# Routing and row dispatch inside the last graph layer, expert by expert rows and weights

## The chip, the cores and the metric

One Trainium2 chip, one NeuronCore. The core has the matrix engine TensorE (PE), VectorE (DVE), ScalarE (ACT), GpSimd (POOL) and SyncE (SP), each with its own instruction stream; they meet through semaphores, and DMA transfers are issued from SP, ACT and POOL. The metric is the time of one execution on the device in microseconds (us); a median of several executions is given. Times inside an execution are counted from the start of the profiled span.

## What is computed

The input is a table x of 6250 rows (nodes) of 256 numbers and 200,000 edges (src, dst). Cut to what matters here:

```python
xn = layernorm(x)
# graph part, three layers; deg = number of edges into a node, at least 1
for i in range(3):
    agg = segment_sum(h[src], dst, 6250) / deg
    z = agg @ Wl[i] + b[i] + h @ Wr[i]
    z = batchnorm_i(z)                 # fixed statistics
    if i != 2: z = relu(z)
    h = z + h
x = x + h + mix(xn)                    # mix: linear attention, summed into x_mix early on
# mixture of experts: 16 experts, 2 per row
xn = layernorm(x)
logits = xn @ gate_w + gate_b          # 6250 x 16
topk_vals, topk_idx = top_k(logits, 2)
topk_w = softmax(topk_vals)
y_e = relu(xn @ w1[e] + b1[e]) @ w2[e] + b2[e]
y = xn + sum over the two chosen e of topk_w * y_e
x = x + layernorm(y) * gamma + beta
```

All of it is float32. The chosen experts differ from row to row, so the rows have to be sorted by expert before the expert matmuls.

## The kernel before

The rows lie in 49 tiles of 128 (48 full ones and a last one of 106 rows). The kernel runs in stages, each a block that ends with a barrier of all engines: sort the edges; build a dense matrix of edge counts; three graph layers; router; dispatch; experts; combine.

**Counts and layers.** The aggregation is a matmul with the counts matrix, which lies in HBM (150 MB) and is read once per layer. It is cut into 12 chunks of 512 destination columns (four row tiles) and a last one for the 49th tile. A chunk of 49 source tiles is loaded in `BATCHES` = 12 batches of four tiles (`batch_tiles`, L61; the last batch has five), 1 MB each, through four slots of SBUF (`load`, L1041, on SP). In `build_stage` (L861) the same batches are stored: ScalarE copies a bucket out of PSUM (L957) and a zero into it (L960), and issues a store (L952) after each batch. Build also zeroes the table `slot_rows` of dispatched rows on SP (L887).

In `gnn_layer` (L1007) TensorE multiplies the high and the low part of h with the counts (`products`, L1081; L1078 for the last chunk). Between the batches it works on the four tiles of the chunk before: it transposes a tile of h (`flip`, L1089), which ScalarE copies out (L1167), and multiplies the tile and its aggregate with the two weight matrices (`project`, L1104 and L1108). That stands behind the batches 0, 1, 3, 5 and 7 of the next chunk. VectorE copies the sums (L1220) and finishes a tile with three operations (`finish`, L1250, L1251, L1257). The work of the last tile stands behind the last chunk: last rows transposed (L1147), a project, a finish.

**Router and dispatch.** `router_stage` (L1294) loads x_mix (L1332, L1334), gate_w and gate_b, and begins the load of all w1 (L1338) on SP; adds x_mix to h, takes the moments of all 49 tiles, has GpSimd raise them to the power −1/2 in one operation (`power`, L858), normalises tile by tile, transposes on TensorE (L1349), multiplies with gate_w (L1356), picks the two best experts with VectorE over all tiles at once, and ranks the rows of an expert with two matmuls against a triangle and a matrix of ones (L1371, L1372). From the counts it works out how many rows each expert has, rounds them up to whole tiles of 128, and gives each row its two places in a table of at most 113 tiles. `dispatch_stage` (L1480) loads all w2 (L1492), b_all (L1493) and b_rows (L1494) on SP, normalises each tile once more (L1502) and scatters it to the table with two indirect DMAs from GpSimd (L1516).

**Experts and combine.** `expert_stage` (L1524) waits for all weights, and then runs over the 113 tiles: row load on SP (L1556, L1563), transpose (L1585), matmul with w1 of the tile's expert, relu, transpose, matmul with w2, store (L1566). `combine_stage` (L1693) gathers the two results of each row, mixes and normalises them: bn_stats L1796, bn_aggr L1797, a small operation L1798, a power on GpSimd (L858).

What sets the order is the program text of each engine; a helper `four_steps` writes a loop as peeled steps and a hardware loop of four.

## Time and profile before

The median of three runs is 4459.38 us (4457.94 to 4460.94). The profiled execution took 4457.04 us, its span 4455.3 us. From the profile cut at the stages' ends:

| stage | us | TensorE busy | VectorE busy | ScalarE busy | GpSimd busy | TensorE clock |
|---|---|---|---|---|---|---|
| sort 0 to 661 | 661 | 362 | 552 | 123 | 129 | 0.73 |
| build 661 to 1496 | 835 | 580 | 750 | 644 | 0 | 0.97 |
| layer 0 1496 to 2180 | 684 | 662 | 518 | 41 | 0 | 0.98 |
| layer 1 2180 to 2831 | 651 | 645 | 98 | 41 | 0 | 0.99 |
| layer 2 2831 to 3485 | 654 | 644 | 100 | 41 | 0 | 0.99 |
| router 3485 to 3633 | 148 | 61 | 95 | 18 | 9 | 0.51 |
| dispatch 3633 to 3775 | 142 | 0 | 25 | 0 | 96 | 0.50 |
| experts 3775 to 4251 | 476 | 468 | 195 | 113 | 0 | 0.99 |
| combine 4251 to 4455 | 204 | 0 | 139 | 54 | 163 | 0.50 |

Where one engine's busy time is near the length of its stage, that engine holds the stage. Where none is, the stage is a chain of steps that wait for each other. The clock is the granted clock as a share of full speed: 1.0 is 2.4 GHz and 0.5 is 1.2 GHz. A busy time of matmuls contains overlaps of pipelined instructions, so the distance between two starts says more than their durations.

### The profile page before, as it was taken

The numbers are of one execution on the slowest core, as the hardware profiler recorded it, in microseconds if no ns is written. First come the engines' busy times: TensorE is split into PE (matmuls) and PEld (weight loads), VectorE is DVE, ScalarE is ACT, GpSimd is POOL, SyncE is SP. The second block draws the span as 40 slices with busy tenths as digits, with TensorE's granted clock in tenths as the row PEclk, the third lists the DMA queues.
The fourth block names the chain that finished last, engine by engine and source line by source line (L and its number), as shares of the span: only waits on it lengthen the run. The fifth ranks groups of instructions, "written<-read, shape, count | busy, mean of one in ns | idle before, by whom it ended". The sixth has DMA issues, their size and how long they took to land. (4 is left out here: it accounts for less than half of the span.)

```text
span 4455.3 us, 64529 instructions
## 1 busy us (share of the span) xinstructions
PE 3421.9 (77%) x14936; PEld 2553.9 (57%) x14938; DVE 2472.1 (55%) x6037; ACT 1073.4 (24%) x2364; POOL 396.3 (9%) x380
## 2 busy tenths in 40 slices
PE   1879327777666699999899999999999520999910
PEld 0555214444333488888788888788888420666600
DVE  7987889999987677777611111311111451444466
ACT  0421003479999300000000000000000100222222
POOL 1530010000000000000000000000000025000077
PEclk6987559999999799999999999999999655999955
DMA  2001014245556577767577677677777432222222
GB/s 87 1 1 43 15 50 177 115 193 240 245 245 249 197 242 243 244 235 245 212 245 249 242 248 244 236 243 242 248 243 242 160 130 85 63 64 64 64 92 90
DMA packets 197068, 754.25 MB, mean 169 GB/s; under 512 B 22742, under 2 KB 105969, under 8 KB 123123
## 3 DMA queue, kind: packets, MB, share of 16 engines
q1 hardware_dynamic: 163764, 568.99, 37.3%
q10 hardware_dynamic: 22464, 157.36, 8.5%
q0 software_dynamic: 10752, 26.81, 1.8%
q8 instruction: 46, 0.75, 0.1%
q14 instruction: 42, 0.34, 0.0%
HBM read 539.62 MB, written 213.45 MB: 169 GB/s over the span
## 5 line engine op out<-in xcount | busy, mean ns | idle before, releaser
L1081 PE MATMUL psum<-counts_slot,h_hi 128*128 128x512 f32 x3528 | 1111.8, 396 | 31.5 <-DMA counts_slot<-counts 31.5
L1081 PE MATMUL psum<-counts_slot,h_lo 128*128 128x512 f32 x3528 | 1091.6, 391 | 0.0
L932 PE MATMUL psum<-hot_col,hot_lane 128*128 128x512 bf16 x2208 | 579.2, 401 | 250.9 <-DVE hot_col L907 172.9
L1081 PEld LDWEIGHTS psum<-counts_slot,h_hi 128*128 128x128 f32 x3528 | 655.5, 189 | 161.8 <-issue 33.1
L1081 PEld LDWEIGHTS psum<-counts_slot,h_lo 128*128 128x128 f32 x3528 | 665.2, 189 | 141.7
L932 PEld LDWEIGHTS psum<-hot_col,hot_lane 128*128 128x128 bf16 x2208 | 309.0, 145 | 521.4 <-issue 445.0
L907 DVE TENSOR_SCALAR hot_col<-iota_h,step_cols 128x512 bf16<-128x512 f16 x2208 | 607.8, 363 | 0.0
L1250 DVE TENSOR_TENSOR z<-psum,bn_rows 128x256 f32<-128x256 f32 x147 | 62.5, 425 | 778.5 <-PE psum L1108 777.3
L1235 DVE TENSOR_TENSOR bn_rows<-bn_rows,counts_slot 128x512 f32<-128x512 f32 (+1 forms) x624 | 412.5, 661 | 39.5 <-DVE bn_rows L1235 23.1
L957 ACT COPY bucket_tiles<-psum 128x512 f32<-128x512 f32 (+1 forms) x637 | 362.0, 568 | 194.3 <-POOLq L943 177.3
L960 ACT COPY psum<-zeros 128x512 f32<-128x512 f32 x636 | 384.4, 604 | 0.0
L1167 ACT COPY hT<-psum 128x256 f32<-128x256 f32 x147 | 54.7, 372 | 882.9 <-PE psum L1089 882.9
L1172 ACT COPY agg<-psum 128x512 f32<-128x512 f32 x36 | 21.1, 586 | 979.0 <-PE psum L1081 979.0
L1392 POOL MEMSET xm_rows<- 128x256 f32 x1 | 0.3, 312 | 2829.1 <-POOLq L96 2829.1
L1220 DVE COPY agg<-psum 128x512 f32<-128x512 f32 x36 | 24.9, 692 | 405.4 <-PE psum L1081 405.4
L905 DVE TENSOR_TENSOR hot_lane<-step_lanes,iota_g 128x1024 bf16<-128x1024 f16 x276 | 194.1, 703 | 68.4 <-PE psum L932 68.1
L1593 PE MATMUL psum<-w,slot_xT 128*128 x452 | 214.8, 598 | 1.2 <-DVE hidden L1664 0.6
L1612 PE MATMUL psum<-w,hidden_T 128*128 x904 | 213.8, 379 | 0.3 <-issue 0.3
L1664 DVE COPY hidden<-psum 128x512 f32<-128x512 f32 x113 | 78.2, 692 | 199.8 <-PE psum L1602 192.3
L1612 PEld LDWEIGHTS psum<-w,hidden_T 128*128 128x128 f32 x904 | 163.0, 190 | 18.1 <-issue 0.6
L1635 ACT COPY slot_xT<-psum 128x256 f32<-128x256 f32 x113 | 42.0, 372 | 470.5 <-PE psum L1593 301.7
L1104 PE MATMUL psum<-wr,hT 128*128 128x256 f32 x588 | 152.5, 381 | 0.0
(286 smaller groups left out, 3720.6 us busy)
## 6 DMA issues: line engine op xcount, KB each, us to landing
counts_slot<-counts SPq DMA_DIRECT2D x396, 1024.0 KB, 4.8
counts<-bucket_tiles ACTq DMA_DIRECT2D x132, 1024.0 KB, 3.9
counts_slot<-counts SPq DMA_DIRECT2D x36, 1280.0 KB, 5.4
w<-in_L_ffn_w SPq DMA_DIRECT2D x32, 512.0 KB, 10.2
counts<-bucket_tiles ACTq DMA_DIRECT2D x12, 1280.0 KB, 4.5
slot_rows<-zeros SPq DMA_DIRECT2D x1, 14464.0 KB
slot_x<-slot_rows SPq DMA_DIRECT2D x113, 128.0 KB, 2.0
slot_out<-slot_y SPq DMA_DIRECT2D x113, 128.0 KB, 1.7
```

Source lines behind the costliest of these rows:

```text
L905: nc.vector.tensor_tensor(hot_lane[:, j], each, iota_g[:], ALU.is_equal)
L907: nc.vector.tensor_scalar(hot_col[:, j, i, :], iota_h[:], mem.cols[:, bass.ds(g * GROUP + i, 1)], None, ALU.is_equal).then_inc(hots, 1)
L932: nc.tensor.matmul(mem.psum[:, bass.ds(bank, CHUNK)], hot_lane[:, j, :, i], hot_col[:, j, i, :], start=False, stop=False, skip_group_check ...
L957: nc.scalar.copy(out, mem.bank[t % BANKS][:, 0:out.shape[-1]]).then_inc(evicted, 1)
L960: nc.scalar.copy(mem.bank[(t - 1) % BANKS], mem.zeros[:]).then_inc(cleared, 1)
L1081: last = nc.tensor.matmul(sums_of[parity(n)][a][:, :], form(rows[:, s, a * P:(a + 1) * P]), form(mem.slot[b % SLOTS][:, i * CHUNK:(i + 1) ...
L1104: nc.tensor.matmul(out[:, 0:D], hT[:, i % 2, a, :], wr[:, a, :], start=(a == 0), stop=(a == HALVES - 1))
L1235: last = nc.vector.tensor_tensor(to, to, part, ALU.add)
L1250: step(nc.vector.tensor_tensor(z1, z[:, 0:D], bias, ALU.add))
L1593: last = nc.tensor.matmul(bank[1][:, :], xT[:, a * P:(a + 1) * P], w1[:, e, a * FF:(a + 1) * FF], start=(a == 0), stop=(a == HALVES - 1))
L1612: last = nc.tensor.matmul(bank[4 + u.slot(2)][:, 0:D], hT[:, u.slot(2), k, :], w2[:, e, k * D:(k + 1) * D], start=(k == 0), stop=(k == FT ...
L1664: nc.vector.tensor_copy(hid[:], bank[1][:, :]).then_inc(hid_ready, 1)
```

## The change

**Batches.** `BATCHES` goes from 12 to 16: three tiles, 768 KB, per batch (four in the last). This holds for build and for all three layers, and the four slots shrink accordingly. The work on the tiles of the chunk before moves from batches 0, 1, 3, 5, 7 to a pattern of four batches per tile, in the function `between`.

**Routing in layer 2.** In the last layer (`routed`) each tile is routed as soon as it is finished. TensorE gets, per tile, the transpose of the normalised rows (`flip_normal`), the gate matmuls (`gate`) and the two ranking matmuls (`rank`). VectorE gets after `finish` the added x_mix, bn_stats, bn_aggr and two small operations (`add_mixed`), the normalisation (`normalise`), 13 operations on 128x16 that pick the experts (`route`) and 7 that give the places (`places`). GpSimd does the power of one column per tile, and two scatters per tile. ScalarE loads x_mix per chunk and copies the transposed rows.

**Fixed regions.** An expert's rows go to a region of 50 tiles of its own in `slot_rows`, so a row's place needs only the running count of its expert (`expert_first`). The zeroing of the table in build is gone; instead GpSimd writes 128 valid rows behind each expert's last row (`fill`).

**Weights by expert.** `router_stage` and `dispatch_stage` are gone. A new `plan_stage` behind the layers issues the weights on SP expert by expert (w1[e], w2[e], with one semaphore each) and works out the list of tiles. In `expert_stage` GpSimd counts up `w_ready` when expert e's fill and weights are there, and SP waits for it before it issues a tile's row load; TensorE no longer waits for all weights. VectorE turns the regions' places into places of the packed results at the start of the experts.

The diff, cut to its core:

```diff
-BATCHES = 12
+BATCHES = 16
 SLOTS = 4
 HEADS, HEAD = 4, 64
 E, FF = 16, 512
 XT = (2 * N + E * (P - 1)) // P

+REGION = (N // P + 1) * P + P
+

 def batch_tiles(b):

-    return (4 * b, 4 if b < BATCHES - 1 else TILES - 4 * (BATCHES - 1))
+    return (3 * b, 3 if b < BATCHES - 1 else TILES - 3 * (BATCHES - 1))
...
-                sp.dma_start(slots.rearrange("p (r m) -> p r m", m=D), mem.zeros[:, 0:D].rearrange("p (r m) -> p r m", r=1).to_broadcast([P, XT, D])).then_inc(pads_out, 16)
...
+                def flip_normal(n, i):
+
+                    pe.wait_ge(xn_ready, chunk_count(n, 4, i + 1))
+                    for a in range(HALVES):
+                        last = nc.tensor.transpose(flips[:, a * P:(a + 1) * P], xn[:, i % 4, a * P:(a + 1) * P], mem.ident)
+                    last.then_inc(xn_flipped, 1)
+
+                def gate(n, i):
+                    pe.wait_ge(xnT_ready, chunk_count(n, 4, i + 1))
+                    for a in range(HALVES):
+                        last = nc.tensor.matmul(routes[:, 0:E], xnT[:, a * P:(a + 1) * P], gate_w[:, a, :], start=(a == 0), stop=(a == HALVES - 1))
+                    last.then_inc(logits_ps, 1)
+
+                def rank(n, i):
+
+                    pe.wait_ge(chosen_ready, chunk_count(n, 4, i + 1))
+                    both = chosen[:].rearrange("p k e -> p (k e)")
+                    nc.tensor.matmul(routes[:, E:3 * E], tri[:], both, start=True, stop=True)
+                    nc.tensor.matmul(routes[:, 3 * E:5 * E], ones[:], both, start=True, stop=True).then_inc(ranks_ps, 1)
+
+                def between(n, i, k, first):
+
+                    if k == 0:
+                        flip(n, i)
+                        if routed and not first:
+                            if not (n == 0 and i == 1):
+                                pe.wait_ge(ranks_read, chunk_count(n, 4, i - 1))
+                            gate(n, i - 1)
+                    if k == 1:
+                        if layer == 0 and i == 0:
+                            degrees(n, 1 if n == CHUNKS else 4)
+                        project(n, i)
+                    if k == 2 and routed and not first:
+                        rank(n, i - 1)
+                    if k == 3 and routed:
+                        flip_normal(n, i)
...
+                    for k in range(1, 4):
+                        between(CHUNKS, 0, k, False)
+                    if routed:
+                        pe.wait_ge(ranks_read, 4 * CHUNKS)
+                        gate(CHUNKS, 0)
+                        rank(CHUNKS, 0)
...
+                    def rstd(n, i):
+                        at = mem.mv[:, chunk_count(n, 4, i), 1:2]
+                        pool.wait_ge(ffn_var, chunk_count(n, 4, i + 1))
+                        power(nc, mem, at, 1).then_inc(ffn_rstd, 1)
+
+                    def send(n, i, slot):
+
+                        r = TAIL if n == CHUNKS and i == 0 else P
+                        pool.wait_ge(spots_ready, chunk_count(n, 4, i + 1))
+                        pool.sem_inc(send_turn, 1)
+                        for k in range(2):
+                            pool.indirect_dma_start(out=mem.slot_rows, out_offset=bass.IndirectOffsetOnAxis(ap=where[0:r, slot, k:k + 1], axis=0),
+                                                    in_=xn[0:r, slot, :], in_offset=None).then_inc(sent[slot], 16)
+
+                    def chunk(n):
+                        for i in range(4):
+                            rstd(n, i)
+                            if not (n == 0 and i == 0):
+                                send(n, i - 1, (i - 1) % 4)
...
+                def add_mixed(n, i):
+                    t = chunk_count(n, 4, i)
+                    if n == CHUNKS:
+                        dve.wait_ge(last_xm, 16)
+                    else:
+                        dve.wait_ge(xm_in, chunk_count(n, 16, 16))
+                    step(nc.vector.tensor_tensor(h[:, t, :], h[:, t, :], xm[:, i, :], ALU.add))
+                    dve.sem_inc(added, 1)
+                    step(nc.vector.bn_stats(moment[:, 0:6], h[:, t, :]))
+                    dve.sem_inc(route_turn, 1)
+                    step(nc.vector.bn_aggr(moment[:, 6:8], moment[:, 0:6]))
+                    nc.vector.tensor_scalar(mem.mv[:, t, 0:1], moment[:, 6:7], 1.0, None, ALU.mult)
+                    nc.vector.tensor_scalar(mem.mv[:, t, 1:2], moment[:, 7:8], EPS, None, ALU.add).then_inc(ffn_var, 1)
+
+                def normalise(n, i):
+                    t = chunk_count(n, 4, i)
+                    dve.wait_ge(ffn_rstd, chunk_count(n, 4, i + 1))
+                    if n != 0:
+                        dve.wait_ge(sent[i], chunk_count(n, 32, 0))
+                    nc.vector.tensor_scalar(xn[:, i, :], h[:, t, :], mem.mv[:, t, 0:1], mem.mv[:, t, 1:2], ALU.subtract, ALU.mult).then_inc(xn_ready, 1)
+
+                def route(n, i):
+                    t, last_tile = chunk_count(n, 4, i), n == CHUNKS and i == 0
+                    dve.wait_ge(logits_ps, chunk_count(n, 4, i + 1))
+                    nc.vector.tensor_tensor(logits[:], routes[:, 0:E], gate_b[:], ALU.add).then_inc(logits_read, 1)
+                    dve.wait_ge(logits_read, chunk_count(n, 4, i + 1))
+                    for k in range(2):
+                        step(nc.vector.reduce_max(best[:, k:k + 1], logits[:], X_AXIS))
+                        step(nc.vector.scalar_tensor_tensor(out=score[:], in0=logits[:], scalar=best[:, k:k + 1], in1=score_rank[:], op0=ALU.is_equal, op1=ALU.mult))
+                        step(nc.vector.reduce_max(best[:, 2:3], score[:], X_AXIS))
+                        step(nc.vector.tensor_scalar(score[:], score[:], best[:, 2:3], None, ALU.is_equal))
+                        mark = nc.vector.tensor_scalar(chosen[:, k, :], score[:], mem.valid if last_tile else 1.0, None, ALU.mult)
+                        if k == 0:
+                            step(mark)
+                            step(nc.vector.scalar_tensor_tensor(out=logits[:], in0=score[:], scalar=-3e38, in1=logits[:], op0=ALU.mult, op1=ALU.add))
+                        else:
+                            mark.then_inc(chosen_ready, 1)
+                    step(nc.vector.tensor_tensor(mem.gates[:, 1, bass.ds(t, 1)], best[:, 1:2], best[:, 0:1], ALU.subtract))
+
+                def places(n, i):
+                    t = chunk_count(n, 4, i)
+                    dve.wait_ge(ranks_ps, chunk_count(n, 4, i + 1))
+                    ranks = routes[:, E:3 * E].rearrange("p (k e) -> p k e", k=2)
+                    step(nc.vector.tensor_tensor(first[:, 1, :], first[:, 0, :], routes[:, 3 * E:4 * E], ALU.add))
+                    step(nc.vector.tensor_tensor(spot[:], first[:], ranks, ALU.add))
+                    step(nc.vector.tensor_tensor(spot[:], spot[:], chosen[:], ALU.mult))
+                    nc.vector.tensor_tensor(first[:, 0, :], first[:, 1, :], routes[:, 4 * E:5 * E], ALU.add).then_inc(ranks_read, 1)
+                    step(nc.vector.tensor_reduce(spot_f[:], spot[:], X_AXIS, ALU.add))
+                    nc.vector.tensor_copy(mem.slots[:, t, :].bitcast(F32), spot_f[:])
+                    nc.vector.tensor_copy(where[:, i % 4, :], spot_f[:]).then_inc(spots_ready, 1)
+                    dve.wait_ge(ranks_read, chunk_count(n, 4, i + 1))
...
+                        if n != 0:
+                            route(n, -1)
+                        for i in range(4):
+                            finish(n, i)
+                            add_mixed(n, i)
+                            normalise(n, i)
+                            if not (n == 0 and i == 0):
+                                places(n, i - 1)
+                            if i < 3:
+                                route(n, i)
...
+                    sp.dma_start(mem.w1[:, e, :, :], f["w1"][e].rearrange("(a p) f -> p a f", p=P)).then_inc(mem.w_in[e], 16)
+                    sp.dma_start(mem.w2[:, e, :, :], f["w2"][e].rearrange("(a p) f -> p a f", p=P)).then_inc(mem.w_in[e], 16)
+                    if e == 0:
+                        sp.dma_start(mem.b1_rows[:], f["b1"].rearrange("e (a p) -> (e a) p", p=P)).then_inc(mem.b1_in, 16)
+                        sp.dma_start(mem.b2_all[:].rearrange("p e d -> p (e d)"), f["b2"].rearrange("e d -> (e d)").partition_broadcast(P)).then_inc(mem.b2_in, 16)
...
+                    weights = sp.value_load(mem.tile_need[0:1, bass.ds(u.value(), 1)], min_val=1, max_val=E)
+                    at = sp.value_load(mem.tile_row[0:1, bass.ds(u.value(), 1)], min_val=0, max_val=E * REGION // P - 1)
+                    after(sp, flipped, u + -1)
+                    sp.wait_ge(w_ready, weights)
+                    sp.dma_start(xs[:, u.slot(2), :], load_v[at]).then_inc(x_in[u.slot(2)], 16)
...
+                def fill(e):
+
+                    pool.indirect_dma_start(out=mem.slot_rows, out_offset=bass.IndirectOffsetOnAxis(ap=mem.beyond[:, e:e + 1], axis=0),
+                                            in_=mem.h[:, 0, :], in_offset=None).then_inc(filled[e % 2], 16)
+
+                for e in range(2):
+                    fill(e)
+                for e in range(E):
+                    pool.wait_ge(filled[e % 2], 16 * (e // 2 + 1))
+                    if e + 2 < E:
+                        fill(e + 2)
+                    pool.wait_ge(mem.w_in[e], 32)
+                    pool.sem_inc(w_ready, 1)
...
-                pe.wait_ge(mem.w1_in, 16 * E)
-                pe.wait_ge(mem.w2_in, 16 * E)
```

**How the order moves.** TensorE at the end of layer 2, before. `h_lo` against `counts_slot` is the last product of the last chunk, `own_rows` the 49th tile of h, `z_2` the last sums, `hT` and `agg` the operands of the last project; the rows behind the branches are the router's first.

```order
L1078 MATMUL psum<-h_lo,counts_slot 128x256
L1089 MATMUL psum<-const_f,own_rows 128x128 x2
L1147 MATMUL psum<-const_f,z_2 128x128 x2
L1104 MATMUL psum<-wr,hT 128x256 x2
L1108 MATMUL psum<-wl,agg 128x256 x2
L1154 UNCONDITIONAL_BRANCH
L1340 UNCONDITIONAL_BRANCH
L1349 MATMUL psum<-const_f,router_rows 128x128 x4
```

The same place now; `ffn_rows` are the normalised rows of a tile, `chosen` its chosen experts.

```order
L1138 MATMUL psum<-const_f,ffn_rows 128x128 x2
L1112 MATMUL psum<-const_f,own_rows 128x128 x2
L1144 MATMUL psum<-gate_w,ffn_rows_T 128x16 x2
L1198 MATMUL psum<-const_f,z_2 128x128 x2
L1127 MATMUL psum<-wr,hT 128x256 x2
L1131 MATMUL psum<-wl,agg 128x256 x2
L1151 MATMUL psum<-chosen,tri_bf 128x32
L1152 MATMUL psum<-chosen,ones_bf 128x32
L1138 MATMUL psum<-const_f,ffn_rows 128x128 x2
L1144 MATMUL psum<-gate_w,ffn_rows_T 128x16 x2
L1151 MATMUL psum<-chosen,tri_bf 128x32
L1152 MATMUL psum<-chosen,ones_bf 128x32
```

Behind the last product stand now the normalised rows, gate and rank of the 48th tile and the same again for the 49th, around the last project.

VectorE in the hardware loop of layer 2, one tile, before. `bn_rows` holds the folded bias, `rdeg` one over the degree; an ISA row computes an address.

```order
L1250 TENSOR_TENSOR z_2<-psum,bn_rows 128x256
L116 REGISTER_ALU
L1251 ISA
L1251 SCALAR_TENSOR_TENSOR z_2<-psum,rdeg,z_2 128x256
L1257 ISA
L1257 TENSOR_TENSOR h<-z_2,h 128x256
```

And now, from the end of the same finish to the first operation of `places`; `bn_rows` in L1390 is the buffer that now holds x_mix.

```order
L1373 TENSOR_TENSOR h<-z_2,h 128x256
...
L1390 TENSOR_TENSOR h<-h,bn_rows 128x256
...
L1392 BN_STATS ffn_stats<-h 128x6
...
L1394 BN_AGGR ffn_stats<-ffn_stats 128x2
...
L1395 TENSOR_SCALAR ffn_mean_rstd<-ffn_stats 128x1
...
L1396 TENSOR_SCALAR ffn_mean_rstd<-ffn_stats 128x1
L1403 TENSOR_SCALAR ffn_rows<-h,ffn_mean_rstd 128x256
L1427 TENSOR_TENSOR expert_first<-expert_first,psum 128x16
```

Between one tile's finish and the next stand now six operations up to the normalised rows, and the 20 small ones of `places` and `route` behind them.

SP ahead of the experts, before: `w` are the expert weights, `slot_x` a tile of dispatched rows.

```order
L1492 DMA w<-in_L_ffn_w 128x4x256 x16
L1493 DMA b_all<-in_L_ffn_b 128x4096
L1494 DMA b_rows<-in_L_ffn_b 64x128
...
L1556 DMA slot_x<-slot_rows 128x256 x2
L1563 DMA slot_x<-slot_rows 128x256 x4
L1566 DMA slot_out<-slot_y 128x256
```

And now; the two pairs are the first of sixteen, TENSOR_LOAD reads a register from the list of tiles.

```order
L1509 DMA w<-in_L_ffn_w 128x2x512
L1510 DMA w<-in_L_ffn_w 128x4x256
L1512 DMA b_rows<-in_L_ffn_b 64x128
L1513 DMA b_all<-in_L_ffn_b 128x4096
L1509 DMA w<-in_L_ffn_w 128x2x512
L1510 DMA w<-in_L_ffn_w 128x4x256
...
L1588 TENSOR_LOAD const_f
L1588 ISA x2
L1589 TENSOR_LOAD const_f
L1589 ISA x2
L1592 ISA
L1592 DMA slot_x<-slot_rows 128x256
```

Both weight matrices are now issued behind the layers, on the queue on which the row loads follow; w1 was issued in the router stage before.

## Rows read from the trace of the kernel before

**Rows 1.** Windows layer 2, router, dispatch: length; PE, PEld, DVE, ACT, POOL busy; clock; DMA share; GB/s

```profile
2831.00:3485.00 654.00, 643.99 (x2942) 537.23 (x2942) 99.64 (x185) 40.54 (x111) 0.00 (x0) 0.99 0.70 243
3485.00:3633.00 148.00, 60.91 (x302) 58.68 (x302) 95.40 (x209) 18.48 (x50) 8.61 (x3) 0.51 0.28 100
3633.00:3775.00 142.00, 0.00 (x0) 0.02 (x1) 24.95 (x98) 0.00 (x0) 96.36 (x98) 0.50 0.44 164
```

**Rows 2.** Timeline of one tile in layer 2's loop: start, duration, engine, line, operation

```profile
2900.50 0.62 PE L1081 MATMUL psum<-counts_slot,h_hi 128*128 128x512 f32 x2
...
2901.41 1.02 PE L1104 MATMUL psum<-wr,hT 128*128 128x256 f32 x4
...
2903.13 0.38 PE L1089 MATMUL psum<-const_f,own_rows 128*128 128x128 f32 x2
...
2903.27 0.71 PE L1081 MATMUL psum<-counts_slot,h_hi 128*128 128x512 f32 x2
2903.34 0.43 DVE L1250 TENSOR_TENSOR z<-psum,bn_rows 128x256 f32<-128x256 f32 x1 [7.59 <-PE psum L1108]
...
2903.93 0.48 DVE L1251 SCALAR_TENSOR_TENSOR z<-psum,rdeg,z 128x256 f32<-128x256 f32 x1 [0.17 <-DVE z L1250]
...
2904.55 0.42 DVE L1257 TENSOR_TENSOR h<-z,h 128x256 f32 x1
```

**Rows 3.** Groups of the router stage: line, engine, operation, count | busy us, mean ns | idle before

```profile
L1356 PEld LDWEIGHTS psum<-gate_w,router_xT 128*128 128x128 f32 x196 | 47.7, 334 | 0.4 <-ACT router_xT L1383 0.4
...
L1420 DVE TENSOR_TENSOR logits<-psum,gate_b 128x16 f32 (+1 forms) x49 | 8.6, 175 | 22.8 <-PE psum L1356 21.5
...
L1372 PE MATMUL psum<-chosen,ones_bf 128*128 128x392 bf16 x4 | 2.1, 534 | 0.0
```

**Rows 4.** The same view of the combine stage

```profile
L858 POOL TENSOR_TENSOR acc_mv<-acc_mv,minus_half 128x1 f32<-128x1 f32 x49 | 28.8, 589 | 6.9 <-DVE acc_mv L1798 5.7
...
L1796 DVE BATCH_NORM_STATS2 acc_stats<-acc 128x6 f32<-128x256 f32 x49 | 20.3, 415 | 0.1
```

**Rows 5.** Timeline of layer 2's last chunk and end, to the router's first load

```profile
3460.83 0.69 DVE L1220 COPY agg<-psum 128x512 f32<-128x512 f32 x1 [14.02 <-PE psum L1081]
...
3464.67 1.03 PE L1104 MATMUL psum<-wr,hT 128*128 128x256 f32 x4
...
3484.06 0.43 DVE L1257 TENSOR_TENSOR h<-z,h 128x256 f32<-128x256 f32 x1
...
3486.31 1.37 SPq L1332 DMA_DIRECT2D xm_rows<-x_mix  x2
```

**Rows 6.** Timeline of the last scatter of dispatch and the first expert tile

```profile
3759.86 1.56 POOL L1516 DMA_INDIRECT slot_rows<-dispatch_rows,dispatch_slot  x1 [0.30 <-issue]
3774.97 0.82 SPq L1556 DMA_DIRECT2D slot_x<-slot_rows  x2
...
3777.17 0.66 PE L1585 MATMUL psum<-const_f,slot_x 128*128 128x128 f32 x2 [1.82 <-DMA slot_x<-slot_rows]
```

**Rows 7.** SP's issue of w2 (timeline), and a stretch in which w1 moves (windows)

```profile
3633.26 23.43 SPq L1492 DMA_DIRECT2D w<-in_L_ffn_w  x16
...
3515.00:3520.00 5.00, 0.00 (x0) 0.00 (x0) 5.00 (x16) 0.00 (x0) 0.00 (x0) 0.50 1.05 388
```

**Rows 8.** DMA issues: operation, queue, count, KB each, median us from issue to landing

```profile
counts_slot<-counts SPq DMA_DIRECT2D x396, 1024.0 KB, 4.8
...
b_all<-in_L_ffn_b SPq DMA_DIRECT2D x1, 2048.0 KB, 13.6
slot_rows<-dispatch_rows,dispatch_slot POOLq DMA_INDIRECT x98, 2.4
```

**Rows 9.** ScalarE in the build stage around a store of counts (timeline)

```profile
1301.15 0.60 ACT L957 COPY bucket_tiles<-psum 128x512 f32<-128x512 f32 x1
...
1302.37 0.59 ACT L957 COPY bucket_tiles<-psum 128x512 f32<-128x512 f32 x1
...
1303.37 0.59 ACT L957 COPY bucket_tiles<-psum 128x512 f32<-128x512 f32 x1
```

396 lines of the change are left out of this document (167 added, 229 removed).

## The prediction

> **What bounds the kernel now.** I read the stages first, then the rows inside the stages that the change touches. The third graph layer is held by TensorE: it is busy 644 of 654 us at clock 0.99, while VectorE is busy 100 us, ScalarE 41 us and GpSimd not at all [rows 1]. A tile's project (L1104) is followed at once by the next flip (L1089) and the next products (L1081), while VectorE finishes the tile beside them, so TensorE waits for nothing there [rows 2]. Router and dispatch are the opposite: 148 us with TensorE at clock 0.51 and busy 61 us, then 142 us with TensorE idle and GpSimd busy 96 us on its 98 scatters [rows 1]. No engine is full in these 290 us; they are a row of steps that wait for each other. So the question is what the same steps cost inside a layer that has every engine but TensorE free, and what is left over behind it.
>
> **A, what goes.** The layer's last VectorE operation ends at 3484.06+0.43 = 3484.5 [rows 5], and the first expert flip starts at 3777.2 [rows 6]. All between them is to be rebuilt elsewhere or goes: −292.7 us.
>
> **B, build.** 16 batches store a chunk instead of 12. ScalarE copies without a gap there; a pair of copies takes 1.00 us (1302.37 to 1303.37) and 1.22 us where a store is issued between them (1301.15 to 1302.37) [rows 9], so 0.22 us for each store more. ScalarE is the engine that sets the pace in the second half only, some 6.4 chunks, 26 stores: +5.7. (If it did so in all 12: +11.) The removed zeroing of the row table is a transfer that nobody waited for: nothing.
>
> **C, smaller batches in the three layers.** A first load of 768 KB instead of 1024 KB, at 4.8 us [rows 8], lands some 0.7 us sooner at each start; in layer 0 the ring holds 12 tiles instead of 16 ahead of the first free slot (four tiles of four products at 0.227 us, +3.6); the last chunk of layers 0 and 1 has its four projects spread over 16 batches (+1 each). Sum +3, between −2 and +8. TensorE's products are the same.
>
> **D, the router's TensorE work in the loop.** A tile adds two transposes, two 16-column matmuls and two 32-column ones. The flip pair that is already in the loop delays the next products by about 0.27 us: 0.14 from L1089 at 2903.13 to the first products at 2903.27, which then take 0.71 instead of 0.62 for their pair [rows 2], and something for the hand-over. The gate matmuls took 47.7 us of weight loads for 49 tiles, 0.97 each, at clock 0.51 [rows 3]; the layer runs at 0.99, so 0.49. The rank matmuls took 0.53 us at half clock for 392 columns [rows 3]; with 32 columns two of them are mostly their fixed part, and I take 0.16, between 0.05 and 0.5. That is 0.92 a tile, between 0.6 (half the gate hidden) and 1.45 (half clock). 44 of the 49 tiles lie in full chunks: 44 × 0.92 = +40, between 27 and 64.
>
> Is anything late in that loop? A tile's period is four batches of three tiles: 48 products at 0.227 us (four from 2900.50 to 2901.41 [rows 2]), 10.9 us, and the project and flip of 2.0, and the 0.9: 13.8 us. From the start of a project TensorE runs the project (1.72), a rank (0.16) and two batches (5.4) and then wants the normalised rows: 7.3 us later. By then must have passed: project to finish 1.93 (2901.41 to 2903.34), the finish 1.63 (2903.34 to 2904.97) [rows 2]; the added residual, priced as L1257 at 0.42, bn_stats 0.41 [rows 4] and three small operations at 0.18 [rows 3], each with a gap of some 0.04: 1.6; GpSimd's power 0.59 [rows 4] and 0.15 to start; the normalising 0.42 and two hand-overs of the like (0.17 was L1251's wait for L1250 [rows 2]): 0.7. Sum 6.6. Slack 0.7 us, so no stall, but thin. VectorE as a whole has 29 operations a tile: 3.7 us for these nine, 20 small ones at 0.175 [rows 3] plus 0.04, 4.3, and its wait for the power, 0.7: 8.7 of 13.8 us. GpSimd's two scatters take some 2.5 us and stand behind the power of the tile.
>
> **E, the last chunk and the tail.** Here nothing covers the chain. Before, it took 23.7 us from the first copy of the last sums (3460.83) to 3484.5 [rows 5]. Now the last chunk's batches are short (its products have half the columns, so I take half of 0.227 us, 0.12, and 0.72 for the six of a batch), and a tile's period is the chain itself: 6.6 from project to normalised rows, flip 0.27, batch 0.72, flip and gate 0.73, batch 0.72, 9.0 us, and about 9.1 since the 13 route operations (2.9) run a little past the moment the finish wants VectorE. The first project starts 3.8 us after the copy [rows 5], 4.5 with the gate and the longer ScalarE list; three periods and one chain later, at +38, the fourth tile's rows are normalised. Then tile 47's flip and gate (1.2), its route (2.9), the last rows' copy and flip (1.2), project 48 (1.9), finish (1.5), moments (1.5), power (0.7), normalise (0.6), flip, copy, gate (1.5), route 48 (2.9), rank (0.3), places (1.6): 17.8. Two scatters of the 106-row tile at 1.56+0.30 [rows 6] are 3.7, and their landing: from 3759.86 to the first expert flip 17.3 us pass, of which 1.6 are its issue, 2.2 the row load of 3774.97, 1.5 the barrier: 12.0. Sum 38+33.5 = 71.5, so +48 against 23.7. If the landing is the 2.4 us that is the median of all 98 scatters [rows 8], 10 less.
>
> **F, the weights.** They are now issued only after the layer: the barrier and the first issue take 1.8 us (3484.5 to 3486.31 [rows 5]); 16.8 MB of weights and 2.1 MB of b_all at the 388 GB/s at which the old router stage moved w1 [rows 7] are 48.7; the row load behind them 2.2 [rows 6], and the flip starts. About +53, and 2 for the second barrier and the row-table reads on SP: +55. The plan's VectorE work and the 31 packing operations on 98 columns at the start of the experts (each between the 0.175 of rows 3 and the 0.41 of rows 4, so 5 to 13 us) lie beside it. "Weights landing by expert" gives nothing in this sum. The row load is issued on SP, as are all 34 weight transfers, and a small transfer behind big ones there lands late: b_all took 13.6 us [rows 8], a row load alone 2.2 (3774.97 to 3777.17 [rows 6]). So the first row load waits for w[15], whatever its semaphore says. Another path gives the same: SP's issue of w2 took 23.43 us for 16 [rows 7], 1.46 each, so 34 take about 42; barrier 1.5; GpSimd's fill must land (2.4 to 12, as for the tail scatter) and the row load 2: 48 to 58.
> The Trainium skill ("DMA: Bandwidth & Descriptors", section "Queues, rings and completion order") says that descriptors of one issuing engine are consumed in ring order on each DMA engine. By that rule the sum is as above, by its absence it is rival 2; the 13.6 us against 2.2 agree with the rule.
>
> **G, experts and combine.** SP now reads two registers ahead of each row load. From 3777.2 to the combine at 4251 a tile takes 474/113 = 4.2 us, and its row load, issued two tiles ahead, 2.2: there is room. A fill lands long before its expert is reached. 0, at worst +5.
>
> **Sum.** −292.7 + 5.7 + 3 + 40 + 48 + 55 = −141. The profiled execution took 4457.0 us, of which the span is 4455.3; that gives 4316. The median of the runs is 2.3 us above that execution: 4319.
>
> **Rivals.** (1) The loop does stall: VectorE's operations in a hardware loop show gaps of 0.16 and 0.14 where an address is computed (L1251, L1257 [rows 2]) where I took 0.04 for the new ones. Nine more such operations are 1 us, which is more than the slack of 0.7, and each further one is paid on TensorE. At 0.5 to 2 us a tile the 44 tiles give +22 to +88: 4341 to 4407, most likely 4360. For it speaks the thin slack, against it that places and route, the greater part, lie outside the chain.
> (2) The row load does overtake the weights and the issues are quick (0.5 us each instead of 1.46, since nothing fills the queue early): then the first expert starts as soon as w[0] and a fill are in, after 34 × 0.5 + barrier + fill + load, some 35 us: 20 less, 4299. Against it: 13.6 us for b_all [rows 8].
> (3) Slower than before: the counts no longer keep up. A full chunk is 12.85 MB, in layer 2 14.4 MB with the residual rows and the scatters. Layer 2 drew 243 GB/s at a DMA share of 0.70 [rows 1], and TensorE set that. If transfers of 768 KB bring less, all 36 chunks become feed-bound: 24 × 12.85/f and 12 × 14.4/f against 52.4 us (196 products at 0.227, four times 2.0) and 56 us; the 141 us are eaten at f = 481/2070, 232 GB/s, and below it the kernel is slower than before (at 220 GB/s by 116 us, 4575). Against it: a slot has three batches, 8.2 us, to be filled again, and 1024 KB land in 4.8 [rows 8], and half-size transfers reached 388 GB/s [rows 7].
> The same page of the Trainium skill, section "Bandwidth", has the rule to batch transfers to at least 1 MiB for 75% of the peak, which speaks against 768 KB. Weighed by the 388 GB/s of 512 KB transfers in flight together, it does not bind here.
> (4) That the change does not do what it says holds for one part, and is in the forecast: the weights do not come by expert.
>
> **How the numbers follow.** Forecast 0.62 (4295 to 4345 by the bounds of B to F: −20 from D and the landing, +25 from D's upper price and a late fill); rival 1 0.20 (4341 to 4407); rival 2 0.08 (4299); rival 3 0.04; the remaining 0.06 are sizes of E or F beyond their bounds, either way. A range of 4290 to 4375 holds the forecast, rival 2 and over half of rival 1: about 0.81. This kernel can be told from no change at about 0.2%, 9 us. Slower by more than that is rival 3, 0.04; within it 0.02; faster 0.94.
>
> **What would show it.** In the changed kernel's profile: layer 2 about 40 + 48 us longer with TensorE busy nearly throughout its full chunks, tile period 13.8; GpSimd's last scatter some 14 us before the layer's end; then some 55 us with TensorE idle and DMA near 388 GB/s, the first row load landing with the last weights; build 6 us longer; layers 0 and 1 and the experts as before. TensorE waits on the normalised rows in the loop would show rival 1; a first expert flip while weights still land, rival 2; TensorE waits on counts, rival 3. The forecast is wrong if the tail scatter lands in 2 us, if the gate costs its half-clock price, or if the fills delay the first expert beyond the weights.

## The result and the profile after

The changed kernel takes 4328.8 us (median of four runs, 4324.4 to 4331.0) against 4460.2 us before (median of four, 4457.9 to 4465.2): ratio 0.9703, interval 0.9686 to 0.9719. The forecast was 4319, range 4290 to 4375. The profiled execution took 4324.4 us, its span 4322.6; the forecast for it was 4316, so 8 us are to be explained.

The table sets the terms of the sum against the two traces. "Issue" is the first load of `wl` at a layer's start, "first flip" the first expert flip (L1585 before, L1635 after). Every time is a start or an end in the timeline.

| term | from, to | before, us | after, us | forecast | measured |
|---|---|---|---|---|---|
| sort (same code) | start, build's first load (`step_words`) | 656.4 | 659.8 | 0 | +3.4 |
| A | layer's end, first flip | 292.7 | gone | −292.7 | −292.7 |
| B, build | that load, issue in layer 0 | 842.4 | 846.0 | +5.7 | +3.6 |
| C, layers 0 and 1 | issue in layer 0, issue in layer 2 | 1337.0 | 1340.8 | +3 | +3.8 |
| D, loop of layer 2 | issue, first copy of the last sums | 625.0 | 663.4 | +40 | +38.4 |
| E, tail | last sums, end of the layer (after: 1.8 us ahead of the first weight issue) | 23.7 | 78.9 | +48 | +55.2 |
| F, start of the experts | from there, first flip | in A | 56.1 | +55 | +56.1 |
| G, experts and combine | first flip, end | 678.1 | 677.6 | 0 | −0.5 |

Sum measured: −132.7, which is also the difference of the two spans, against −141. The tail is 7 too long, and the sort, whose code is the same, took 3.4 longer; in the traces of all runs of this study build's first load comes between 655.5 and 664.3, so this term is scatter. The other errors come to 2.1 us at most each.

**The stages.** Busy time of each engine by stretch, the changed kernel (columns: stretch, its length, PE busy (instructions), PEld, DVE, ACT, POOL, granted clock, DMA share, GB/s): nearly all of layer 2's loop, then its tail with the clock in four pieces, the start of the experts, the experts.

```profile
2850.00:3500.00 650.00, 649.66 (x3090) 533.52 (x3090) 301.33 (x1266) 52.32 (x142) 108.17 (x127) 1.00 0.78 263
...
3505.00:3520.00 15.00, 11.04 (x69) 9.30 (x67) 8.92 (x38) 2.25 (x6) 3.13 (x4) 1.00 0.42 131
3520.00:3550.00 30.00, 22.47 (x128) 20.08 (x126) 18.38 (x84) 2.54 (x7) 7.55 (x9) 0.83 0.26 82
3550.00:3560.00 10.00, 4.77 (x16) 3.96 (x17) 4.47 (x23) 1.41 (x4) 2.13 (x3) 0.61 0.10 37
3560.00:3590.00 30.00, 3.11 (x13) 1.98 (x11) 7.77 (x38) 0.37 (x1) 5.70 (x5) 0.50 0.06 18
...
3590.00:3645.00 55.00, 0.34 (x1) 0.18 (x1) 19.43 (x51) 0.24 (x1) 4.01 (x5) 0.50 1.01 353
3645.00:4118.00 473.00, 468.01 (x2034) 321.71 (x2034) 195.59 (x454) 112.85 (x339) 11.50 (x12) 0.99 0.21 66
```

Against [rows 1]: TensorE stays full in the loop (649.7 of 650 us) while VectorE's work goes from 100 to 301 us and GpSimd's from nothing to 108. The whole router is hidden there, at the price of TensorE's own share of it. What is left over is the tail, where the clock falls to 0.83 and then 0.5, and 55 us in which only the DMA engines work.

**The loop.** Timeline of one tile in a full chunk of layer 2, after (start, duration, engine, line, operation, what ended the idle time before it):

```profile
3306.30 1.02 PE L1127 MATMUL psum<-wr,hT 128*128 128x256 f32 x4
...
3308.29 0.42 DVE L1366 TENSOR_TENSOR z<-psum,bn_rows 128x256 f32<-128x256 f32 x1 [1.67 <-PE psum L1131]
...
3311.91 0.57 POOL L860 TENSOR_TENSOR ffn_mean_rstd<-ffn_mean_rstd,minus_half 128x1 f32 x1 [8.31 <-DVE ffn_mean_rstd L1396]
3312.51 0.41 DVE L1403 TENSOR_SCALAR ffn_rows<-h,ffn_mean_rstd 128x256 f32 x1 [0.80 <-POOL ffn_mean_rstd L860]
...
3313.65 0.38 PE L1138 MATMUL psum<-const_f,ffn_rows 128*128 128x128 f32 x2
```

From the project's start the normalised rows take 6.62 us (ready at 3312.92; the sum had 6.6), and TensorE flips them after 7.35 (at 3313.65; 7.3), without idle time before it. Less a hand-over of 0.05, which is what passes where TensorE does wait for the rows, the slack is 0.68 us, where the sum gave 0.7. The fourth tile of a chunk, which has the batch of four tiles in its way, has some 0.9 more. The period of a tile is 13.76 us, forecast 13.8 (the fourth tile's is 14.67). In the whole stretch 2850 to 3480, TensorE waits once for counts, 0.3 us, and never for the rows.

**The tail.** The same view of the last tiles:

```profile
3543.28 1.91 PE L1127 MATMUL psum<-wr,hT 128*128 128x256 f32 x4
3546.36 0.42 DVE L1366 TENSOR_TENSOR z<-psum,bn_rows 128x256 f32<-128x256 f32 x1 [1.38 <-PE psum L1131]
3550.64 0.44 PE L1138 MATMUL psum<-const_f,ffn_rows 128*128 128x128 f32 x2 [2.56 <-DVE ffn_rows L1403]
...
3557.03 0.69 PE L1198 MATMUL psum<-const_f,z 128*128 128x128 f32 x2 [3.39 <-DVE z L1480]
...
3565.34 0.69 PE L1138 MATMUL psum<-const_f,ffn_rows 128*128 128x128 f32 x2 [4.15 <-DVE ffn_rows L1403]
...
3575.33 1.55 POOL L1284 DMA_INDIRECT slot_rows<-ffn_rows,ffn_where  x1 [0.30 <-issue]
...
3590.70 0.39 SPq L1509 DMA_DIRECT2D w<-in_L_ffn_w  x1
```

TensorE waits 2.6 to 4.2 us at each step for VectorE, and what it then does is slower: the project's L1127 takes 1.91 us for what took 1.02 in the loop. The finish (L1366) of the last chunk's tiles starts every 10.30 us (3515.46 to 3546.36), not every 9.1. Behind the last scatter, 15.4 us pass to the first weight issue. The instructions of the line that ends the stage (columns: line, queue, operation, count: duration in ns, when) tell what the last 8 of these are:

```profile
L1049 POOLq COMPARE_BRANCH  x1: 38/38/38, 3581.5 to 3581.5; - x1
L1049 POOLq DRAIN  x1: 8069/8069/8069, 3581.7 to 3581.7; - x1
```

GpSimd leaves its program at 3581.5, 4.6 us after the last scatter's issue ended, and its drain at the end of the stage then takes 8.07 us. The kernel before has the same at the end of dispatch, also after 98 scatters, 8073 ns at 3766.2: the "12.0" of the prediction was 4.6 of landing and 8 of drain.

**The start of the experts.** DMA issues of the changed kernel (columns as in rows 8):

```profile
counts_slot<-counts SPq DMA_DIRECT2D x540, 768.0 KB, 4.2
...
w<-in_L_ffn_w SPq DMA_DIRECT2D x32, 512.0 KB, 10.1
```

and the timeline of SP and TensorE there:

```profile
3634.15 0.71 SPq L1510 DMA_DIRECT2D w<-in_L_ffn_w  x1
3642.33 5.54 SPq L1592 DMA_DIRECT2D slot_x<-slot_rows  x4
...
3645.01 0.69 PE L1635 MATMUL psum<-const_f,slot_x 128*128 128x128 f32 x2 [8.94 <-DMA slot_x<-slot_rows]
```

SP issues the last of 34 transfers at 3634.2, 43.5 us after the first (forecast 42); by the packets of SP's queue this one is in at about 3644. The first row load waits for the fill, which GpSimd issues at 3636.4 and which lands 5.7 us later; it lands 2.6 us after its issue, and the flip follows. Both paths of the forecast end within 1 us of each other, so the trace alone does not say which one binds.

### The profile page after: what moved, and what is told of

It reads as the page before. It is cut to its first block and busy times, and to the rows that moved or that the text cites. A ratio compares the mean times of both kernels' runs of the same rounds, so it can differ in the third digit from the quotient of the medians.

```text
span 4322.6 us, 68019 instructions
## 1 busy us (share of the span) xinstructions
PE 3421.3 (79%) x15026; PEld 2532.4 (59%) x15028; DVE 2623.8 (61%) x7061; ACT 1077.9 (25%) x2364; POOL 433.5 (10%) x444
## 5 line engine op out<-in xcount | busy, mean ns | idle before, releaser
L1102 PE MATMUL psum<-counts_slot,h_hi 128*128 128x512 f32 x3528 | 1139.3, 404 | 33.4 <-DMA counts_slot<-counts 33.4
L907 DVE TENSOR_SCALAR hot_col<-iota_h,step_cols 128x512 bf16<-128x512 f16 x2208 | 632.3, 453 | 0.0
L1366 DVE TENSOR_TENSOR z<-psum,bn_rows 128x256 f32<-128x256 f32 x147 | 62.4, 425 | 621.2 <-PE psum L1131 620.0
L957 ACT COPY bucket_tiles<-psum 128x512 f32<-128x512 f32 (+1 forms) x637 | 360.7, 566 | 194.0 <-POOLq L943 173.9
L905 DVE TENSOR_TENSOR hot_lane<-step_lanes,iota_g 128x1024 bf16<-128x1024 f16 x276 | 218.6, 792 | 69.8 <-PE psum L932 69.4
L1728 DVE COPY hidden<-psum 128x512 f32<-128x512 f32 x113 | 78.2, 692 | 199.9 <-PE psum L1652 194.3
L1127 PE MATMUL psum<-wr,hT 128*128 128x256 f32 x588 | 156.2, 389 | 0.0
L1131 PE MATMUL psum<-wl,agg 128*128 128x256 f32 x588 | 153.2, 383 | 0.0
L1792 POOL DMA_INDIRECT gathered<-slot_out,slots x98 | 99.7, 1017 | 480.2 <-PEq L1775 456.8
L1227 ACT COPY ffn_rows_T<-psum 128x256 f32<-128x256 f32 x49 | 18.3, 373 | 501.7 <-PE psum L1138 501.7
```

Of the source, the lines that this page charges most:

```text
L905: nc.vector.tensor_tensor(hot_lane[:, j], each, iota_g[:], ALU.is_equal)
L907: nc.vector.tensor_scalar(hot_col[:, j, i, :], iota_h[:], mem.cols[:, bass.ds(g * GROUP + i, 1)], None, ALU.is_equal).then_inc(hots, 1)
L957: nc.scalar.copy(out, mem.bank[t % BANKS][:, 0:out.shape[-1]]).then_inc(evicted, 1)
L1102: last = nc.tensor.matmul(sums_of[parity(n)][a][:, :], form(rows[:, s, a * P:(a + 1) * P]), form(mem.slot[b % SLOTS][:, i * CHUNK:(i + 1) ...
L1127: nc.tensor.matmul(out[:, 0:D], hT[:, i % 2, a, :], wr[:, a, :], start=(a == 0), stop=(a == HALVES - 1))
L1131: last = nc.tensor.matmul(out[:, D:2 * D], agg[:, a, i * P:(i + 1) * P], wl[:, a, :], start=(a == 0), stop=(a == HALVES - 1))
```

## The experiments

Differences between stages are taken from the profiled executions, against the changed kernel's 54.3 (first weight issue to first flip), 80.7 (last sums to first weight issue), 677.6 (first flip to end) and 663.4 (layer 2 to the last sums).

**What the start of the experts waits for.** First the weights of experts 2 to 15 are issued by GpSimd inside the expert stage, behind the fill of the same expert.

```
-                for e in range(E):          # plan, SP
+                for e in range(2):
...
+                def weights(e):             # experts, GpSimd
+                    pool.dma_start(mem.w1[:, e, :, :], ...)
+                    pool.dma_start(mem.w2[:, e, :, :], ...)
...
+                    if e + 2 < E:
+                        weights(e + 2)
```

> The changed kernel, but only the weights of experts 0 and 1 (and the two biases) are issued in plan_stage; GpSimd issues those of expert e+2 in the expert stage, when the fill of expert e has landed. Theory (the 54 us between the first weight issue and the first expert flip are SP's issuing and the drain of 18.9 MB, not the plan): 4.2 MB are left, 11 us, so now the plan's VectorE work (14 us), a barrier (1.5), a fill (1+2.5) and a row load (2.5) set the start: about 21 us instead of 54, 33 us less, near 4295 us. The experts keep their 473 us, since an expert's 1 MB takes 3 us of transfer and its matmuls some 29 us. Rival (weights that arrive beside the experts disturb row loads and stores, or GpSimd issues them too slowly): the stage grows by what the start gains, 4315 to 4330 us.

Measured: 4307.6 us, ratio to the kernel before 0.9659 (0.9643 to 0.9675). First issue to first flip 18.7 instead of 54.3, as expected; first flip to end 694.8 instead of 677.6. What it saves at the start is half given back. The row loads show where, in the landing times of this kernel's row loads from 3590 to 3660:

```profile
DMA to landing us min/median/max: 2.1/5.7/7.1
```

and in the 50 us from the first flip (columns as for the stages):

```profile
3610.00:3660.00 50.00, 36.05 (x125) 20.75 (x126) 15.20 (x40) 7.74 (x23) 33.73 (x41) 0.82 1.00 365
```

while the changed kernel has in its first 50:

```profile
3645.00:3695.00 50.00, 47.51 (x190) 30.09 (x191) 18.00 (x42) 10.85 (x33) 11.50 (x12) 0.94 0.29 93
```

Beside the weights, with the DMA engines full, a row load takes 5.7 us in the median and 7.1 at most; the changed kernel's took 1.9 to 2.6. TensorE waits for five of them behind the first flip, 11.5 us in all, and what is left of the 17.2 goes with the lower clock, 0.82 against 0.94, that comes with the waits.

Second, all 16 fills are moved into the plan stage, and the weights stay on SP. If the first row load only waits for the fill, it comes earlier; if it waits for the weights ahead of it, nothing moves.

```
+                pool.wait_ge(beyond_set, 1)            # plan, GpSimd
+                for e in range(E):
+                    pool.indirect_dma_start(out=mem.slot_rows, ...)
```

> The changed kernel with all sixteen fills moved into plan_stage, where they run beside the weights; the first row load then needs no fill in the expert stage and is issued some 6 us earlier, at about 46 us after the first weight issue instead of 51.6. Theory A (a row load on SP's queue waits for the weights ahead of it): the last weights land some 53 us after their first issue, the row load with them, so the first flip moves by 1 us at most and the row load takes some 7 us to land. Theory B (the row load does not wait for the weights; the fill set the start): the row load lands in 2.5 us and the first flip comes 5 to 6 us earlier, at 48 to 49 us.

Measured in one run: 4330.5 us. The first flip comes 58.9 us after the first issue, later than 54.3: the 16 fills move in the same 50 us as the weights, SP's last weight issue comes 48.0 us behind its first instead of 43.5, the stage's end waits for the fills (3647), and the row load, issued at 3649.0 when the weights are all but in, lands in 2.1 us. So the run does not tell whether a row load passes the weights on SP's queue. Inconclusive for that question.

Third, both together, with the fills of the first two experts in the plan and the rest in the expert stage.

```
+                for e in range(2):                     # plan, GpSimd
+                    pool.indirect_dma_start(out=mem.slot_rows, ...)
...
+                    if e + 2 < E:                      # experts, GpSimd
+                        weights(e + 2)
```

> Weights of experts 2 to 15 issued by GpSimd in the expert stage, as in the run before, and only the fills of experts 0 and 1 moved into plan_stage. Theory (the start of the experts is plan, barrier, row load, when weights and fill are out of the way): about 18 us from the first weight issue to the first flip instead of 54, some 3 us less than with the fills in the expert stage; near 4291 us. Rival: the stage's end waits some 9 us longer once GpSimd has issued transfers in it, as it did behind the last scatters of layer 2 (the last one landed after 6 us, the next stage began 9 us later with every queue idle): then about 27 us, 4300 us.

Measured: 4305.9 us, ratio 0.9655 (0.9639 to 0.9671): 17.1 us to the first flip, 693.1 from there. The loss is again behind the first flip: 15.1 of 15.5 us in the first ten tiles, most of which come 4.5 to 7.1 us apart instead of 4.1.

Fourth, the same with all 16 fills in the plan (`for e in range(E)` there), to see the end of a stage that has 16 scatters in it and little else to wait for.

> All sixteen fills in plan_stage, and the weights of experts 2 to 15 issued by GpSimd in the expert stage, so that the fills are the last thing in plan_stage: they end some 25 us after the first weight issue. Theory (a stage in which GpSimd issued indirect transfers ends 7 to 9 us after their landing, on GpSimd's side): the next stage begins at about 34 us, 7 to 9 us behind the last landing. Rival (the 9 us in layer 2 were still the landing of the short last scatter, which the trace shows too short): it begins 1.5 to 2 us behind the last landing, at about 27 us.

Measured in one run: 4327.7 us. The last fill landed at about 3628.7 and the next stage began at 3631.0, 2.3 us behind it, so the theory (7 to 9 us) falls. The first flip came after 39.2 us, behind the 16 fills. The rows of the line that ends the plan stage, this kernel and then the third one (16 and 2 fills since the stage began):

```profile
L1506 POOLq DRAIN  x1: 1366/1366/1366, 3628.9 to 3628.9; - x1
```

```profile
L1506 POOLq DRAIN  x1: 223/223/223, 3598.8 to 3598.8; - x1
```

So the end of a stage is no constant of 8 or 9 us. The drain is 0.22 us for 2 scatters, 1.37 for 16, 8.07 for 98: 0.08 to 0.11 us for each indirect transfer that GpSimd has issued since its last drain.

**What the tail's 80.7 us are.** TensorE gets work that nobody reads (products of the unit matrix into a free bank) where it waits for VectorE, so that its clock should not fall.

```
+                def warm(times):
+                    for _ in range(times):
+                        nc.tensor.matmul(bank[1][:, 0:D], mem.ident, wr[:, 0, :], start=True, stop=True)
...
+                        if n == CHUNKS - 1:
+                            warm(5)
+                        if n == CHUNKS:
+                            warm(8)
```

(and `warm(6)` ahead of the flip of the last rows and of the last rank)

> The changed kernel; TensorE multiplies weights into an unused bank (256 columns, 5 to 8 matmuls at a place) while it waits in the last chunk of layer 2 and behind it, ahead of the normalised rows, of the last rows' flip and of the last rank. Nothing else changes. Theory (the last chunk's period of 10.3 us instead of the 9.1 of my sum, and part of the tail, is the granted clock, which falls to 0.83 and then 0.5 there, with a project of 1.91 us at half clock instead of 1.03): the finish starts some 2.0 us behind the project instead of 3.1, three periods give 3 us, project 48 another 1.7, flips and gates 1.5; layer 2 some 6 us shorter, 4322 us. Rival (the chain there is VectorE's and GpSimd's, TensorE's clock hardly counts, or the added matmuls get in the way): 0 to 3 us longer.

Measured: 4315.4 us, ratio 0.968 (0.9664 to 0.9697). Last sums to first weight issue 74.3 instead of 80.7: −6.4. The stretch that stood at 0.83 above:

```profile
3515.00:3545.00 30.00, 26.30 (x168) 23.22 (x167) 20.46 (x97) 3.56 (x10) 9.28 (x11) 0.99 0.27 88
```

and the project of one of its tiles:

```profile
3516.80 1.03 PE L1127 MATMUL psum<-wr,hT 128*128 128x256 f32 x4
```

The clock is 0.99, L1127 takes 1.03 instead of 1.91, and a tile's period, from project to project, is 8.94 (3516.80, 3525.75, 3534.69) instead of 10.30; forecast was 9.1. Of the tail's 7.4 us over the forecast, 6.4 are the clock. The median moved by 13; the profiled execution by 11.5, of which 4.2 lie in the sort, whose code is the same.

Then GpSimd's drain is spread: one in each chunk of layer 2, behind the power of the chunk's second tile.

```
+                            if i == 1:
+                                nc.gpsimd.drain()
```

> The changed kernel; GpSimd drains its queue once in each chunk of layer 2, where it waits for VectorE anyway. The trace shows a drain of 8.07 us at the end of layer 2, behind 98 indirect transfers, 1.37 us behind 16 of them and 0.22 behind 2: some 0.08 us for each transfer since the last drain. Theory: with ten transfers left the drain at the end takes 0.8 us, layer 2 ends 7 us earlier, 4321 us. Rival (the drain at the stage's end takes its 8 us whatever was drained before, or the ones in the loop hold up the powers behind them): no gain, or a loss.

Measured: 4317.6 us, ratio 0.9679 (0.9663 to 0.9695). The drain at the stage's end, in the same view as above:

```profile
L1049 POOLq DRAIN  x1: 867/867/867, 3582.5 to 3582.5; - x1
```

Last scatter's issue to first weight issue is 8.2 us instead of 15.4, last sums to first weight issue 74.8. Ten scatters are left for this drain, 0.087 us each. The drains inside the loop cost next to nothing there: layer 2 to the last sums takes 664.1 us, and 663.4 to 663.9 in the eight traces that have this loop without drains and without longer chains. Of the 7.2 us, 5.8 arrive in the tail; one of its tiles takes 11.67 us instead of 10.30, and why is not shown.

The third candidate was the form of the last scatters, which have 106 rows and take 1.55 us to issue, where those of 128 rows take 0.96 to 1.03. They are made full; the 22 lanes that hold no row are sent to rows of the table that are read by nobody.

```
-                        r = TAIL if n == CHUNKS and i == 0 else P
+                        r = P
...
+                        nc.vector.tensor_tensor(where[:, i % 4, :], spot_f[:], aside[:], ALU.add)
```

> The changed kernel; the last two scatters of layer 2 take all 128 rows instead of 106, the 22 others going to rows of the table that no expert uses. Theory (a scatter of 106 rows ends late: 1.57 us to issue instead of 0.96, and the next stage begins 13.8 us behind its issue, where a scatter of 128 rows lands in 2.4 us and sixteen of them left only 2.3 us between the last landing and the next stage): 2 x 0.6 us of issue and some 9 us of landing less; layer 2 about 10 us shorter, 4319 us. Rival (the 9 us belong to the end of this stage, which frees many semaphores): 1 us shorter.

Measured: 4319.6 us, ratio 0.9684 (0.9668 to 0.97); last sums to first weight issue 78.2, so −2.5 and not −10, with the drain still at 8.07 us. That the median is 9 us lower, as the theory had it, is luck: the stage that was changed gives 2.5 of it. The landing times of the last two scatters from their issue, in the changed kernel and in this one:

```profile
DMA to landing us min/median/max: 5.0/5.6/6.2
```

```profile
DMA to landing us min/median/max: 2.4/2.9/3.4
```

So a scatter of 106 rows does land later, the last one by 2.8 us. What falls is that this is the 9 us at the stage's end: those are the drain, as the run with drains in the loop shows.

**How thin the loop's slack is.** VectorE's chain of a tile is made longer by 3, and by 8, additions (0.42 us each and a gap of some 0.04) ahead of the residual sum, on a value that is not read any more.

```
+                    z1 = z1s[:, i % 2, :]
+                    for _ in range(3):                  # 8 in the second
+                        step(nc.vector.tensor_tensor(z1, z1, bias, ALU.add))
```

> The changed kernel with three more VectorE operations of 128x256 (0.46 us each with their gap, 1.4 us) between a tile's finish and its residual, in layer 2 only; they write a scratch tile. The trace shows that the normalised rows are ready 1.9 us before TensorE wants them. Theory: the full chunks keep their period of 13.76 us a tile; only the five tiles of the last chunk and the tail pay, 7 us. Rival (my sum of before, slack 0.7 us): 0.7 us for each of 44 tiles, 31 us, and 7.

> The same with eight more operations, 3.7 us. Theory (slack 1.9 us): a tile's period grows by 1.8 us to 15.6, 44 tiles 79 us, and the last five tiles 18: about 97 us, near 4425 us. Rival (slack 0.7): 3.0 us a tile, 132 and 18, about 150 us, slower than the kernel before.

Measured, one run each: 4359.9 and 4501.5 us. With three, layer 2 to the last sums takes 691.5 us (+28.1) and the tail 8.8 more, near the rival's 31 and 7: in the mean a tile pays 0.64 us, 1.4 of chain less the slack. The theory's slack of 1.9 us had been read from the fourth tile of a chunk, which has a batch of four tiles in its way (rows ready at 3507.73, flipped at 3509.77); the three others have 0.6 to 0.7, and 0.8 to 1.2 in the first two chunks. With three additions the fourth tile never waits, and the three others wait 0.56 to 0.67 us in most chunks. With eight, the loop takes 160.3 more and the tail 20.9, and the kernel is slower than before the change. TensorE's waits in 2850 to 3480, of the run with three and of that with eight (line, what it waited for: us in total, times, longest):

```profile
PE psum L1138 <- DVE ffn_rows L1406: 18.1, 25, 1.8
```

```profile
PE psum L1138 <- DVE ffn_rows L1406: 91.7, 33, 5.6
```

The waits are where they should be, on the normalised rows. A wait of 5.6 us has a second price. Two stretches of the run with eight, the batch that follows a wait of 5.6 us and the next 4 us (columns as for the stages):

```profile
3330.40:3336.00 5.60, 5.55 (x14) 4.36 (x15) 0.95 (x7) 0.37 (x1) 2.00 (x2) 0.50 0.12 47
3336.00:3340.00 4.00, 4.00 (x22) 3.40 (x21) 2.42 (x13) 0.68 (x2) 0.00 (x0) 0.98 0.60 195
```

The batch takes 5.6 us at clock 0.50, where its 12 products take 2.7 at 0.227 each. Over the whole loop this run's waits for the rows add up to 118.9 of the 160.3 us, in 44 tiles; the other 41 are batches such as this one (the mean clock from 2850 to 3650 is 0.96 instead of 1.00) and what each restart costs; how they divide was not measured. In the run with three additions, with waits of at most 1.8 us, the loop's clock stays at 1.00.

**What smaller batches cost by themselves.** The kernel before, with 16 batches of three tiles in place of 12 of four, and nothing else.

```
-BATCHES = 12
+BATCHES = 16
```

> The kernel before with BATCHES = 16, three tiles in a batch, and nothing else of the change. Theory (terms B and C of the prediction): build some 4 to 6 us longer, layer 0 some 3 us, layers 1 and 2 within 1 us each; 4467 us. Rival (transfers of 768 KB feed TensorE less well): the full chunks of layers 1 and 2 get longer than 52.4 us, 20 us or more in all; or, on the other side, no difference at all.

Measured: 4475.3 us, ratio 1.0034 (1.0022 to 1.0047). Build 852.2 instead of 842.4 (+9.8, where the theory had 4 to 6), layer 0 +3.7, layer 1 +0.8, layer 2 +0.4, sort +2.5. But in the changed kernel, with the same 16 batches, build is only 3.6 longer. The first 50 us of build, in this kernel and in the changed one (columns as above):

```profile
658.90:708.90 50.00, 29.68 (x111) 15.70 (x111) 45.25 (x146) 9.66 (x18) 0.53 (x1) 0.90 1.00 343
```

```profile
659.80:709.80 50.00, 38.37 (x145) 20.64 (x147) 49.90 (x164) 13.54 (x25) 0.53 (x1) 0.92 0.16 64
```

With the zeroing of the row table the DMA engines are full for these 50 us, and VectorE gets 146 instructions done; without it 164, at a DMA share of 0.16. The 18 instructions are some 5 us. In build the code of the two kernels differs in this transfer alone, but for the length of the slots, so the comparison is a test of it: at the start of build's second chunk the kernel without it is 6.1 us ahead, at build's end 6.2, and in all twelve traces without it build takes 845.5 to 847.7. Nothing waits for the transfer but SP's last line in the stage. What it slows are register loads: TensorE reads the place of each product from SBUF (L925). Those loads in the same stretch, with the zeroing and without (line, queue, operation, count: duration in ns, min, median, max):

```profile
L925 PEldq TENSOR_LOAD <-step_words x13: 1511/2014/2044, 665.2 to 708.4; - x13
```

```profile
L925 PEldq TENSOR_LOAD <-step_words x17: 590/593/1491, 665.0 to 708.2; - x17
```

GpSimd's (L941) take 0.99 us against 0.29. TensorE gets 111 instead of 145 products done, and VectorE waits 4.0 us for it. So removing the transfer gave about 6 us back, and the batches took 9.8. Those lie in the later chunks: by the first copy (L957) of each chunk the kernel with 16 batches is 1.2 us ahead at the start of the fourth, then loses 2.5, 2.7 and 1.5 us in three chunks and 0.8 in each of the six full ones behind them.

**Pacing the weights by use.** Weights of expert e+2 are issued when TensorE has flipped the first tile of expert e, fills of the first two experts in the plan.

```
+                    if e + 2 < E:
+                        begun = pool.value_load(mem.tile_first[0:1, e:e + 1], min_val=1, max_val=XT)
+                        pool.wait_ge(flipped, begun)
+                        weights(e + 2)
```

> As the run with the fills of experts 0 and 1 in plan_stage and the weights of experts 2 to 15 issued by GpSimd, but GpSimd issues those of expert e+2 only when the first tile of expert e is about to be transposed, one expert at a time. In that run the first expert flip came 17 us behind the first weight issue, and the experts and combine took 693 us instead of 678, since row loads took up to 7.4 us beside the weights. Theory (all weights at once hold up the row loads; one expert's 1 MB at a time does not): first flip at 17 us, experts and combine 678 to 682, the whole 37 us less than the changed kernel by its stages, near 4290 us. Rival (any weight transfer holds up the row loads that are due with it): 1 us for each of 14 experts, no better than the unpaced run.

Measured: 4312.6 us, ratio 0.9664 (0.9648 to 0.968). The first flip comes after 17.4 us, but from there 700 us pass, more than the 693.1 without pacing. The theory falls. Against the changed kernel 6.6 us are lost in the first six tiles and 2.8 between the 46th and the 76th, but 12.7 between the 91st and the 106th: the experts are uneven, one has about 45 tiles and several only one, and in a run of small ones two experts ahead is too late. Such a run in this kernel (columns as for the stages), where TensorE has 35 of 40 us and the DMA engines 256 GB/s:

```profile
3993.00:4033.00 40.00, 35.04 (x139) 22.66 (x138) 13.81 (x32) 7.62 (x23) 16.10 (x19) 0.91 0.79 256
```

**All of it together.** The warm tail, the drain in the loop, the full last scatters, weights and fills of experts 0 to 2 in the plan and the others from GpSimd, each when so many tiles have been flipped as a ramp of two per expert says, or six fewer than lie ahead of its own first one, whichever is smaller.

```
+                step(nc.vector.tensor_scalar(begin[:], begin[:], -6.0, 1.0, ALU.add, ALU.max))
+                step(nc.vector.tensor_scalar(ramp[:], mem.iota[0:1, 0:E], 2.0, -5.0, ALU.mult, ALU.add))
+                step(nc.vector.tensor_scalar(ramp[:], ramp[:], 1.0, None, ALU.max))
+                step(nc.vector.tensor_tensor(mem.tile_first[:], begin[:], ramp[:], ALU.min))
```

> What the runs pointed to, put together: TensorE kept busy in the tail of layer 2, GpSimd's drain in the loop, the full last scatters; and the weights and fills of experts 0 to 2 in plan_stage, those of the other 13 from GpSimd in the expert stage, expert e when two tiles per expert have been transposed, or six tiles ahead of its first one if that is earlier. By the stages of the runs before: tail 6.4, drain 7.2 and scatter 2.5 us less; first flip some 18 us behind the first weight issue instead of 54, 36 less. Theory (the row loads bear 1 MB in 8 us beside them, since a row load of 2 us has some 6 us of time): experts and combine at 678 to 682 us; together some 50 us less than the changed kernel, near 4278 us. Rival (row loads slow down beside any weights, as in both runs with weights from GpSimd): 690 to 700 us there, near 4292 us.

Measured: 4276.6 us (4275.1 to 4282.0), ratio to the kernel before 0.959 (0.9573 to 0.9607), 0.988 of the changed kernel. Last sums to first weight issue 62.4 (−18.2), to the first flip 18.1 (−36.2), from there 684.1 (+6.5, 2 above the theory's range). The start of its experts, their first tiles and the rest (columns as for the stages):

```profile
3572.00:3590.00 18.00, 0.34 (x1) 0.18 (x1) 15.05 (x36) 0.24 (x1) 4.70 (x4) 0.50 0.89 322
3590.00:3640.00 50.00, 46.05 (x171) 27.75 (x172) 21.68 (x58) 9.76 (x30) 15.18 (x18) 0.89 0.57 189
3640.00:4069.00 429.00, 426.06 (x1865) 294.59 (x1863) 179.25 (x416) 102.85 (x310) 17.54 (x21) 1.00 0.26 82
```

The weights now land beside 50 us in which TensorE is busy for 46.

## Why the prediction was right, step by step

The sum was right to 8 of 133 us, but not every term for the reason given.

- **What bounds, and A.** Right: 290 us of steps that wait for each other [rows 1] fit into a loop in which only TensorE is full.
- **B, +5.7 forecast, +3.6 measured.** Right by luck: two errors cancel. The batches alone cost 9.8. The 0.22 us a store is right where ScalarE sets the pace (0.8 a chunk for four stores in the last six full chunks), but three chunks before them lost 6.7 together, which the sum did not have and which stays unexplained. The removed zeroing, priced at nothing because nobody waits for it, gave about 6: while it filled the DMA engines, TensorE's register loads took 2.0 us instead of 0.6.
- **C, +3 and +3.8.** Right in total, and the kernel before with 16 batches gives +4.5 for the same two layers.
- **D, +40 and +38.4.** Right by its steps: period 13.8 and 13.76, slack 0.7 and 0.68. The two runs with longer chains show that the slack is that small, and hence that rival 1 was a matter of 1 us per tile. Of its nine gaps two came (0.15 and 0.14 us, ahead of L1392 and L1394), and the sum of 6.6 had room for them.
- **E, 71.5 and 78.9.** The term that was mis-sized, and the larger part of the 8 us. The step that failed is the durations: copied from a loop with TensorE at full clock into a chain in which TensorE waits 2.6 to 4.2 us at a time. Its clock fell to 0.83 and 0.5, and holding it up took 6.4 of the 7.4 us off. The last scatter's 12.0 us "landing", taken from [rows 6], was right in size and wrong in kind: 4.6 are landing, 8.07 a drain that grows with the scatters issued before. The lower bound of 10 less was never to be had by a faster scatter (2.5 by full ones), but by draining earlier (5.8 in the tail).
- **F, 55 and 56.1.** The size is right. The 388 GB/s were not reached: over 3590 to 3650 the DMA engines moved 20.2 MB at 337 GB/s in the mean, mostly 355 to 375 in the steady part; SP's issue (42 forecast, 43.5 measured) and the fill, which ended the second path, made the same time. That second path was right by luck: 34 issues of 1.46 us are 50 and not 42, so it should have read 56 to 65; an issue took 1.28 us in the mean. Of the reason given, that the row load stands behind w[15] on SP's queue, nothing is shown: moving the fill forward delayed the weights too, and the 13.6 us of b_all, on which the reason leaned, are those of the largest transfer, 2 MB [rows 8], and not of a small one. What is shown is that the weights of 14 experts cost it: without them the first flip comes after 17 to 19 us. The rule of the Trainium skill ("DMA: Bandwidth & Descriptors", section "Queues, rings and completion order") that one issuer's descriptors are consumed in ring order on each DMA engine is neither confirmed nor refuted here.
- **G, 0 and −0.5.** Right, with less room than the sum had. A row load is issued not two tiles (8.4 us) ahead of its flip but 5.2 in the steady stretch, where it was 6.6 in the kernel before. A load of 2.0 us fits into that; one of 5.7 to 7.1 beside weights does not, which is where the 17 us of the run with weights beside the experts went.
- **Rival 3.** 540 transfers of 768 KB landed in 4.2 us and fed the loop at 263 GB/s, DMA share 0.78, with one wait of 0.3 us. The rule of the Trainium skill ("DMA: Bandwidth & Descriptors", section "Bandwidth") to batch transfers to at least 1 MiB does not bind, as weighed. The point at which the change turns slower was reached from another side: 3.7 us more chain on VectorE did it.

## What to carry to other kernels

Work that is a row of waits costs little in a loop with one full engine, as long as its chain ends before that engine asks for it; so compute the chain against the engine's period in the worst place of the loop, and check the slack there before adding one more operation. Price the tail at the clock that a waiting TensorE gets and not at the loop's, and let weights that are needed one after the other land beside the first tiles, paced by use and far enough ahead, instead of in front of them. A transfer that nobody waits for is not free where it fills the DMA engines beside an engine that reads its registers from memory.

## What the runs showed of the hardware that was not expected

- GpSimd's drain at the end of a stage takes 0.08 to 0.11 us for each indirect transfer issued since its last drain: 223 ns for 2, 867 for 10, 1366 for 16, 8069 and 8073 for 98. Spreading it over the loop, where GpSimd has time, takes 7.2 us off the stage's end.
- An indirect scatter of 106 rows takes longer to issue than one of 128, 1.55 us against 0.96 to 1.03, and lands later, 5.0 and 6.2 us from its issue against 2.4 and 3.4.
- Register loads from SBUF slow down while a large transfer fills the DMA engines: 2.0 us against 0.6 on TensorE, 0.99 against 0.29 on GpSimd, at DMA shares of 1.00 and 0.16.
- TensorE's granted clock falls after waits of a few us inside a kernel that is otherwise full: 0.83 in the mean of 30 us of the tail, between waits of 2.8 to 3.0 us, 0.50 in the batch behind a wait of 5.6 us, and 0.98 in the next stretch. Matmuls that nobody needs, put into the tail's waits, held it at 0.99 in the stretch that had 0.83.
- A 512 KB weight issue on SP takes 0.39 to 0.51 us for the first five and then, behind others that have not landed, mostly 1.97 and 0.71 in turn: SP's 34 issues took 43.5 us, and the last transfer was in some 10 us later.
